# The D term of a selective scan, moved from the start of a batch's sum to four later steps

**Trace summary.** The page is one execution under the profiler, slowest core; times in us unless marked ns, Lnnn a source line. Parts: engine busy times, 40 slices in busy tenths (PEclk is TensorE's granted clock), DMA queues, the critical chain, the costliest instruction groups (busy, mean ns, idle before and its releaser), DMA issues.

```text
span 6711.7 us, 115066 instructions
## 1 busy us (share of the span) xinstructions
PE 5850.8 (87%) x40310; PEld 4551.9 (68%) x40311; DVE 5178.7 (77%) x5126; ACT 4895.1 (73%) x9266; POOL 4504.2 (67%) x2936
## 2 busy tenths in 40 slices
PE   6889899898898998988989989839968888888888
PEld 5788788887888888888888888826623434343434
DVE  4888998998999989989899898912256666676764
ACT  5999899898998998999989989903324444544444
POOL 4999999999999999999999999912202222222223
PEclk9999999999999999999999999969978999999999
DMA  1111121121111111112112122131122212223120
GB/s 52 67 70 71 68 73 65 66 73 63 71 71 65 75 62 71 73 63 71 66 70 74 62 71 71 68 95 37 36 54 41 51 40 47 53 35 58 32 55 8
DMA packets 174288, 405.30 MB, mean 60 GB/s; under 512 B 18304, under 2 KB 133248, under 8 KB 140944
## 3 DMA queue, kind: packets, MB, share of 16 engines
q1 hardware_dynamic: 163920, 377.74, 18.7%
q0 software_dynamic: 9792, 20.10, 1.0%
HBM read 348.56 MB, written 49.22 MB: 59 GB/s over the span
## 4 chain that ended last, share of the span: by engine, by line
POOL 43%; PE 22%; issue 18%; DVE 7%; DMA 4%; ACT 3%; SPq 1%; POOLq 0%; DVEq 0%; ACTq 0%
POOL state L832 39%; PE psW L2126 3%; PE psW L1945 3%; POOL b_diag L836 2%; DMA ks<-parts_dram 2%; DVE neg_max L1587 2%; DMA parts_dram<-parts 2%; PE psW L2130 2%; ACT pT L1214 2%; PE psY L1955 1%; PE psW L2141 1%; PE psB L2152 1%; POOL x_sorted L845 1%; PE psC L2152 1%; DVE state L1321 1%
## 5 line engine op out<-in xcount | busy, mean ns | idle before, releaser
L832 POOL TENSOR_TENSOR state<-state,c_ring 128x1024 f32<-128x1024 f32 x1536 | 3653.7, 2402 | 290.6 <-DVE state L1321 287.5
L1321 DVE TENSOR_TENSOR_SCAN state<-decay,psD 128x1024 f32<-128x1024 f32 x1536 | 3417.6, 2271 | 326.3 <-PE psD L1744 199.1
L1002 ACT ACTIVATE decay<-dt,a_neg 128x511 f32<-128x511 f32 x3072 | 2037.1, 712 | 312.1 <-DVE state L1321 310.5
L1743 PE MATMUL psD<-ident,dT 128*128 128x128 f32 x9216 | 1571.9, 281 | 337.4 <-DVE state L1321 326.1
L1013 ACT ACTIVATE dT<-uT,bT 128x384 f32<-128x384 f32 x3072 | 1706.0, 605 | 0.0
L1753 PE MATMUL psYT<-ident,state 128*128 128x128 f32 x12288 | 1630.4, 277 | 59.1 <-POOL state L832 41.1
L1753 PEld LDWEIGHTS psYT<-ident,state 128*128 128x128 f32 x12288 | 1415.5, 143 | 89.3 <-POOL state L832 78.4
L1743 PEld LDWEIGHTS psD<-ident,dT 128*128 128x128 f32 x9216 | 1110.0, 144 | 515.0 <-DVE state L1321 413.2
L1744 PE MATMUL psD<-b_diag,uT 128*128 128x128 f32 x6144 | 1212.9, 280 | 0.0
L1744 PEld LDWEIGHTS psD<-b_diag,uT 128*128 128x128 f32 x6144 | 952.6, 196 | 0.0
L788 POOL TENSOR_TENSOR rstd<-vare,neg_half 128x4 f32<-128x4 f32 x32 | 32.6, 1018 | 820.1 <-DVE vare L1307 820.1
(11 more groups left out here) (324 smaller groups left out, 7055.1 us busy)
## 6 DMA issues: line engine op xcount, KB each, us to landing
c_ring<-c_dram SPq DMA_DIRECT2D x256, 1024.0 KB, 4.7
parts_dram<-parts SPq DMA_DIRECT2D x32, 576.0 KB, 5.7
qs<-parts_dram SPq DMA_DIRECT2D x96, 192.0 KB, 6.0
ks<-parts_dram SPq DMA_DIRECT2D x96, 192.0 KB, 6.3
xt_in<-x_sorted SPq DMA_DIRECT2D x72, 96.5 KB, 1.9
h_in<-h_dram SPq DMA_DIRECT2D x17, 384.0 KB, 3.4
y_in<-y_tok SPq DMA_DIRECT2D x17, 384.0 KB, 4.1
w_sb<-w SPq DMA_DIRECT2D x4, 1536.0 KB, 19.8
```

The costliest lines, as they stand in the source:

```text
L832: pool.tensor_tensor(state[v % STATES][:], state[v % STATES][:], by, ALU.mult).then_inc(weighed.sem, 1)
L1002: last = act.activation(decay[v % DECAYS][:, j, 1:T], dt[par][:, m, 1:T], ACT.Exp, scale=a_neg[:, m, n:n + 1])
L1321: dve.tensor_tensor_scan(flat(state[v % STATES]), flat(decay[v % DECAYS]), flat(psD[v % 2]), 0.0, ALU.mult, ALU.add).then_inc(scanned.sem, 1)
L1743: pe.transpose(psD[v % 2][:, j, c * P:(c + 1) * P], dT[n % DRIVES][:, c, m * P:(m + 1) * P], ident[:])
```

**Old kernel.**

- time, median of 3 runs: 6718.81 us (6717.53 to 6724.35)
- the profiled execution's own time: 6713.62 us
- its span: 6711.7 us
- TensorE clock granted, mean: 0.963 of full
- PE, DVE, ACT, POOL busy: 87%, 77%, 73%, 67% of the span

**Computes.**

```python
def step(h, ins):
    xt, Bt, Ct, dtt = ins
    A_bar = jnp.exp(A * dtt[..., None])
    h = A_bar * h + dtt[..., None] * Bt[:, None, :] * xt[..., None]
    y = jnp.einsum('bn,bdn->bd', Ct, h)
    return (h, y)
...
_, ys = jax.lax.scan(step, h0, ins)
y = ys.transpose(1, 0, 2)
y = y + D * xc
y = y * jax.nn.silu(z)
return y @ out_w
```

**Change tried.** The twelve products of `open_sum` become `skip_term`, three products for one token chunk, issued in steps 16 to 19 of the batch's own units (steps 112 to 115 of the loop's count). The sum is opened by the transposes of the batch's unit 0 and 1, which start each of the three PSUM banks. Unit 0 is added one step earlier, and units 0 to 3 go to steps 99, 100 and 101 as one, two and one.

```diff
+SKIP_STEPS = (16, 17, 18, 19)
...
             def add_up(b, v):
 
                 after(pe, weighed, b, v + 1)
+                if v == 0:
+                    after(pe, gated, b, 0)
                 for j, n, m in blocks(v):
                     for c in range(TC):
+                        opens = n == 0 and m == 0 and (c == 0 or c * M3 // TC > (c - 1) * M3 // TC)
                         mm = pe.matmul(block_of(c, m), state[v % STATES][:, j, c * P:(c + 1) * P], ident[:], is_transpose=True,
-                                       start=False, stop=(n == NS - 1), skip_group_check=True)
+                                       start=opens, stop=(n == NS - 1), skip_group_check=True)
                 mm.then_inc(summed.sem, 1)
 
-            def open_sum(b):
-
-                after(pe, gated, b, 0)
+            def skip_term(b, c):
+
                 after(pe, xc_ready, b, 1)
-                for c in range(TC):
-                    for m in range(M3):
-                        mm = pe.matmul(block_of(c, m), xc[:, m, c * P:(c + 1) * P], diag_d[:, m, :],
-                                       start=((c * M3 + m) % TC == 0), stop=False, skip_group_check=True)
-                mm.then_inc(opened.sem, 1)
+                for m in range(M3):
+                    mm = pe.matmul(block_of(c, m), xc[:, m, c * P:(c + 1) * P], diag_d[:, m, :],
+                                   start=False, stop=False, skip_group_check=True)
+                if c == TC - 1:
+                    mm.then_inc(opened.sem, 1)
...
-                    return ((), (), (0, 1), (2, 3))[s - UB - 2]
+                    return ((), (0,), (1, 2), (3,))[s - UB - 2]
...
-                    if s == UB + 3 and nxt:
-                        open_sum(b + 1)
                     if s < UB + 2:
                         add_up(b, s - 2)
                     elif nxt:
                         for v in adds_at(s):
                             add_up(b + 1, v)
+                        if s - UB in SKIP_STEPS:
+                            skip_term(b + 1, SKIP_STEPS.index(s - UB))
...
-            open_sum(0)
             for v in range(2):
                 drive_up(0, 0, v)
             for s in range(START):
                 drive_up(0, 0, s + 2)
                 for v in adds_at(s):
                     add_up(0, v)
+                if s in SKIP_STEPS:
+                    skip_term(0, SKIP_STEPS.index(s))
```

**Outcome.** The kernel needs nearly the same time, 0.45% less.

| | before | after |
|---|---|---|
| time, median of 5 runs | 6720.63 us (6717.53 to 6724.35) | 6689.44 us (6686.59 to 6694.73) |
| ratio to before | | 0.9955, 95% interval 0.994 to 0.997 |
| the profiled execution's own time | 6713.62 us | 6689.44 us |
| its span | 6711.7 us | 6687.5 us |

What follows compares the result with a forecast made beforehand. No engine is near full during the recurrence; which gaps close at the batch boundary and open later decides. Savings of 15 x (2.6 + 0.84 - 1.2) = 34 us give 6685 us, range 6660 to 6709.

Steps and rivals of the forecast that it cites:

- The main cause: Batch boundary: TensorE's D term, 4.14 us, precedes the next drive and first transposed states, so DVE waits for a state buffer.
- The boundary's gain: Batch boundary: DVE gains 2.6 us of waiting for the sum and 0.84 us for a drive, in each of 15.
- the mean wait for the sum: DVE at the batch boundary, until the first sum frees a state buffer: 39.2 us in 15 boundaries, 2.6 us each, gained.
- one wait for a drive: DVE at the batch boundary, after the wait for the sum: 0.84 us more for the next drive, gained.
- The later cost: Four steps given three products each: 1.33 of 4.14 us fits idle TensorE time, about half the rest hides; 1.2 us charged per boundary.
- The rival that would have ended slower: Four loaded steps cost DVE nearly all of 4.14 us: 23 us lost, 6742 us; chance 0.05 of slower by over 0.2%.

**Why the forecast of 34 us saved came close, and which of its sizes were off.**

**The main cause was as forecast.** The whole D term stood on TensorE between the read of the finished sum and the next batch's first adds, so that DVE had no free state buffer. With the twelve products moved to four later steps, DVE's waits for the sum went from 39.2 us in 15 boundaries to none, and the kernel from 6720.63 to 6689.44 us (ratio 0.994 to 0.997). With the new order of adds, but the products left at the boundary, the kernel took 6711.75 us beside 6713.26 of the kernel before on that chip: nothing gained, since DVE then waits 1.8 to 3.5 us for the next drive in place of the sum. With the products moved and the adds left in their old steps it took 6700.15 us beside the same 6713.26, part of the gain, and DVE still waited 13.3 us for the sum. The earlier add is the other part. In that trace the clock fell in every boundary, and the wait was longest, 1.4 to 2.1 us, where the granted clock was lowest (0.79 or 0.80); what the earlier add is worth at full clock no run shows.

**The boundary's gain was sized too high.** The forecast added up the mean wait for the sum, 2.6 us, and one wait for a drive, 0.84 us: 3.44 us a batch. Over the six scans behind the read of the finished sum it was 1.92 us (16.88 to 14.95). The two waits were read rightly: the 0.84 us stood in all 15 boundaries, and the stretch was 3.45 us longer than the 13.43 us that it takes at full clock without either. What failed is the step "DVE then gains the 2.6 us and, by this one boundary, the 0.84 us", which lets nothing take their place. After the change TensorE's clock fell to half in 13 of 15 boundaries, against 9 of 15 before, behind the same idle 2.7 to 2.9 us of TensorE. Its drives then come late, DVE waits up to 1.6 us for one, and the stretch takes 15.19 us on the mean of the 13 in place of 13.43: 1.5 us a batch that the forecast did not have. Where the clock was full the change gained 2.48 us (15.91 to 13.43), and where it had fallen 2.34 (17.53 to 15.19); the four more boundaries at low clock bring the mean down to 1.92. Why the clock fell in more of them stays open. With the gap filled by transposes that nobody reads it was 1.00 in all 15 boundaries of either order.

**The later cost was sized too high as well.** The forecast charged 1.2 us a batch for the four loaded steps: it set 4.14 us of products against 1.33 us in which TensorE was idle, and took a little over half of the rest as hidden. (The 1.33 us were those of a stretch of 16 us; in the 10.11 us of units 16 to 20 TensorE was idle for 1.02.) The cost was 0.10 us: units 16 to 26 (of the 96 that a batch is cut into, each one scan on DVE) take 24.78 us in the three kernels with the products there and 24.68 in the four without. The 4.14 us were those of a boundary where the clock had fallen; at full clock, as in the loaded steps, the products take 2.8 us, 0.7 a step and not 1.04. And TensorE sets no pace there: in units 16 to 20 it is now busy for all of the 10.11 us, and they took 10.11 us before as well, because DVE, with its scans and statistics, is busy all the time and the drives are made two units ahead. Another 0.09 us of the 0.19 by which units 12 to 26 are longer (36.67 against 36.48) come from two batches alone: behind the two boundaries at full clock units 12 to 16 took 12.47 us in place of 11.80, with ACT and POOL busy without a break. The two errors had opposite signs: 3.44 less 1.2 makes 2.24 us a batch, where 1.92 less 0.19 makes 1.73.

**What the forecast did not have.** Of those 1.73 us the routing steps (units 30 to 37) took back 0.42: 25.06 us against 24.64. They scatter from 23.9 to 26.4 us in both kernels, but the mean was 24.9 to 25.3 us in the four kernels without the products at the boundary and 24.6 to 24.8 in the three with them; no run tried why. In the first batch one addition on DVE ran 5 us longer, and that batch was 3.2 us longer, once. A whole batch is 1.27 us shorter, and the recurrence 17.2 us in the two profiled executions (4262.6 to 4245.4). These differ by 24.2 us in all; 6.9 us of that lie behind the last scan (2342.9 to 2336.0), in stages with no change, which took 2331.5 to 2342.9 us in seven traces. The profiled execution of the kernel before, 6713.62 us, was moreover faster than all five timed ones (from 6717.53 us), which makes the other 7 us of the medians' 31. So the traces show 17 us for the change, the two orders with the gap filled 20 us by their ratios (0.9957 and 0.9987), and the medians 31 with an interval from 20 to 40. That the 31 us came so near to the 34 is in part luck: of two errors against each other, and of that scatter.

**The rival that would have ended slower**, the loaded steps costing DVE nearly all of 4.14 us, is refuted: leaving the D term out altogether gives 0.9959, no faster than 0.9955.

**What to carry to other kernels.**

A block of work that follows a hand-over between engines belongs where the waiting engine does not wait for it; here 2.8 us of matmuls cost 2.5 us at the boundary and 0.1 us in steps where drives were already two ahead. Before a row is multiplied by the number of batches, look at the granted clock of its stretch and at a second batch: one boundary's 4.14 and 3.40 us were 2.8 and 1.77 in the next. And ask what will wait once the wait is gone: here slow drives took 1.5 us a batch of the forecast gain. Closing one engine's gap is worth only what the engines beside it have in hand: with TensorE's gap filled the boundary was 1.52 us shorter, and 0.53 us of that came back by unit 16, where ACT and POOL were full.

**What the runs showed of the hardware.**

**The clock fell behind the same idle gap in some batches and not in others.** TensorE waits 2.74 to 2.93 us in every boundary of both kernels, and the granted clock fell behind it in 9 and in 13 of 15. With 24 unread transposes in the gap (2.78 us busy, 0.12 to 0.31 us idle left) it fell in none of 30. The Trainium skill, page "TensorE: Matmul & The Clock Gate", section "What's actually happening", has it that "the default state is throttled, and activity releases the throttle". The trace agrees in that the clock stayed full in 30 of 30 boundaries with the gap filled and fell in 22 of 30 without.

**DVE's addition of two SBUF tensors can be held up by POOL for several instructions.** The addition of the embedded rows and the positions takes 0.96 us at the start of both kernels, where POOL is idle. The 15 others in each met a weighing on POOL, and each ended 0.81 to 0.82 us behind the end of one. Most took 1.16 to 1.68 us, but in the first batch the addition took 3.57 us before and 8.51 us after. Before, it ended at 195.17 us, inside POOL's lengthened `b_diag` (1.12 us; its median is 0.37):

```profile
191.60 3.57 DVE L1329 TENSOR_TENSOR h_odd<-rows_in,pos_sb 128x768 f32<-128x768 f32 x1
...
194.29 1.12 POOL L836 TENSOR_SCALAR b_diag<-ident,bT 128x128 f32<-128x128 f32 x1
```

After, `b_diag` ran undisturbed, two more weighings followed at once, and the addition ended 0.8 us behind the last of them (at 200.04 us, POOL at 199.22):

```profile
191.53 8.51 DVE L1330 TENSOR_TENSOR h_odd<-rows_in,pos_sb 128x768 f32<-128x768 f32 x1
...
194.17 0.45 POOL L837 TENSOR_SCALAR b_diag<-ident,bT 128x128 f32<-128x128 f32 x1
...
194.51 4.71 POOL L833 TENSOR_TENSOR state<-state,c_ring 128x1024 f32<-128x1024 f32 x2
```

It took 3.6 us in the three traces with the D term at the boundary and 8.5 us in the four without; why POOL goes on ahead of DVE in those stays open. The Trainium skill, page "SBUF — State Buffer", section "Who interferes with whom", says that a DVE instruction with two SBUF inputs contends with a GpSimd instruction that reads SBUF, and calls what they share "an exclusive lock". The traces agree, and here DVE stayed blocked through more than one instruction of POOL.
